# Ranks of edges in a graph network kernel: keys brought to all partitions by a transfer per group, two look-up banks, and picking and adding up a group later

**Profiler page.** The page is one execution under the profiler, slowest core; times in us unless marked ns, Lnnn a source line. Parts: engine busy times, 40 slices in busy tenths (PEclk is TensorE's granted clock), DMA queues, the critical chain, the costliest instruction groups (busy, mean ns, idle before and its releaser), DMA issues. The chain is left out here.

```text
span 9877.0 us, 63496 instructions
## 1 busy us (share of the span) xinstructions
PE 4786.1 (48%) x14448; PEld 1694.6 (17%) x14499; DVE 7738.4 (78%) x11138; ACT 4078.3 (41%) x5781; POOL 7207.3 (73%) x7431
## 2 busy tenths in 40 slices
PE   3347000007725777777288888888534444200002
PEld 2322000002212222222022222222211222100002
DVE  8997999668868888888388888888646767588872
ACT  0006444225504777777222222222124554477750
POOL 5777777767777777777677777777677777777767
PEclk6558555558956887887587777777667777655555
DMA  7324667544442333333211111111110111244432
GB/s 259 92 53 120 246 247 251 184 136 164 152 145 53 82 80 81 81 79 80 45 30 29 26 29 28 29 26 29 25 16 22 60 44 44 59 142 139 142 112 54
DMA packets 560372, 917.52 MB, mean 93 GB/s; under 512 B 233401, under 2 KB 418922, under 8 KB 509694
## 3 DMA queue, kind: packets, MB, share of 16 engines
q10 hardware_dynamic: 97032, 462.15, 12.3%
q1 hardware_dynamic: 228662, 294.79, 9.7%
q0 software_dynamic: 234304, 156.53, 9.5%
HBM read 505.87 MB, written 406.95 MB: 92 GB/s over the span
## 5 line engine op out<-in xcount | busy, mean ns | idle before, releaser
L1743 POOL DMA_INDIRECT hs<-tab_h,src_i x3136 | 2987.3, 953 | 1078.2 <-issue 952.0
L1337 POOL DMA_INDIRECT en<-tab_s,src_i x1568 | 1489.3, 950 | 559.6 <-issue 476.7
L2038 PE MATMUL tp_ps<-w_pair,x 128*128 128x512 f32 x1568 | 1142.9, 819 | 216.4 <-DVE prod_b L2176 216.1
L2461 POOL DMA_INDIRECT rows_src<-out_rows,pos x784 | 757.4, 966 | 239.0 <-issue 238.7
L2473 POOL DMA_INDIRECT hs<-tab_h,ptr x784 | 741.2, 945 | 239.0 <-issue 239.0
L839 PE MATMUL turn<-ident,tot 128*2 128x128 f32 x2 | 0.7, 374 | 1258.8 <-DVEq L875 1258.8
L1197 DVE SCALAR_TENSOR_TENSOR same<-row_ps,keys,same 128x384 bf16<-128x384 f32 (+2 forms) x1176 | 564.9, 480 | 28.0
L2173 DVE TENSOR_TENSOR prod_a<-tp_ps,zz 128x768 f32<-128x768 f32 x392 | 374.5, 955 | 268.8 <-PE tp_ps L2039 254.7
L1192 DVE SCALAR_TENSOR_TENSOR same<-row_ps,keys,before 128x128 bf16<-128x128 f32 x1568 | 440.0, 343 | 184.5 <-PE row_ps L1038 166.7
L806 DVE TENSOR_TENSOR_SCAN sheld<-skeep,sheld 128x1088 f32<-128x1088 f32 (+1 forms) x196 | 377.9, 1928 | 243.7 <-ACT sheld L798 243.4
L1078 PE MATMUL look_ps<-hot_lo_t,place 128*98 128x512 f32 x784 | 537.1, 773 | 0.0
(11 more groups left out here) (436 smaller groups left out, 13949.6 us busy)
## 6 DMA issues: line engine op xcount, KB each, us to landing
sums<-rows ACTq DMA_DIRECT2D x98, 1088.0 KB, 4.2
wide<-lh_rows SPq DMA_DIRECT2D x336, 256.0 KB
sums<-rows ACTq DMA_DIRECT2D x147, 512.0 KB
ev_rows<-zeros ACTq DMA_DIRECT2D x16, 3136.0 KB
raw<-ev_rows ACTq DMA_DIRECT2D x49, 1024.0 KB, 4.9
r<-in_edge_attr_2x ACTq DMA_DIRECT2D x49, 1024.0 KB
y_rows<-r ACTq DMA_DIRECT2D x49, 1024.0 KB
y<-y_rows SPq DMA_DIRECT2D x49, 1024.0 KB
```

What stands on the lines that cost most here:

```text
L1337: pool.indirect_dma_start(en[s][:, g, :], None, tab_s0, bass.IndirectOffsetOnAxis(ap=src_i[:, p * 2 * CH + g:p * 2 * CH + g + 1], axis=0)) ...
L1743: pool.indirect_dma_start(rows[k][:, g, :], None, tab_h, bass.IndirectOffsetOnAxis(ap=src_i[:, t * CH + g:t * CH + g + 1], axis=0)).then_i ...
L2038: nc.tensor.matmul(o, x2[k][:, a, b * EP:(b + 1) * EP], w3_cols, start=True, stop=False)
L2461: pool.indirect_dma_start(rows_src, bass.IndirectOffsetOnAxis(ap=pos2[s][:, g:g + 1], axis=0), out_rows[s][:, g, :], None).then_inc(sent_r ...
```

**Starting point.**

- time, median of 3 runs: 9876.78 us (9870.2 to 9880.85)
- time of the profiled execution: 9879.18 us, span 9877.0 us
- busy: DVE (VectorE): 7738.4 us, 78%
- busy: POOL (GpSimd): 7207.3 us, 73%
- busy: PE (TensorE): 4786.1 us, 48%
- busy: ACT (ScalarE): 4078.3 us, 41%
- row matmul `row_ps`, all 392: 709.7 to 4748.1 us of the span

**Task.**

```python
edge_index = jnp.stack([src, dst])          # dst is sorted, src is random
h = relu(layernorm(x)); x = x + L0(h, edge_attr3_2x32, src, dst, ...)   # attention by dst
h = relu(layernorm(x)); x = x + segment_sum(h[src], dst)
h = relu(layernorm(x)); x = x + L2(h, edge_index, edge_attr_4, edge_attr_8, ...)
h = relu(layernorm(x)); x = x + L3(h, edge_index, ...)                  # softmax and sum by SRC
```

**Patch.** The row of keys is no longer built on TensorE. For each group one transfer brings the group's 512 int32 keys from DRAM (`src_t`) to all 128 partitions, into one of four buffers `key_wide` (256 KB written), up to three groups ahead; VectorE reads it from SBUF where it read PSUM. The transfer of two key rows for each chunk, the matmul and its bank go away. The free bank becomes a second look-up bank, the look-up of group n no longer waits for the pick of group n-1 but for that of n-2, ScalarE picks group n-1 where it picked n, TensorE adds up group n-2 where it added up n-1, and `same` gets a third buffer. The result of a batch is taken out and turned back one step later, and GpSimd's hold in the second stage allows one group more.

```diff
--- before.py
+++ after.py
@@ -973,8 +973,7 @@
                 self.hot_lo = [sb(st, f"hot_lo{k}", [EP, CH, 128], BF16) for k in range(2)]
                 self.hot_hi = [sb(st, f"hot_hi{k}", [EP, CH, NB], BF16) for k in range(2)]
                 self.keys = [sb(st, f"keys{k}", [EP, CH]) for k in range(2)]
-                self.key_rows = [sb(st, f"key_rows{k}", [2, CH * EP], BF16) for k in range(2)]
-                self.parts = sb(st, "parts", [2, 1, EP], BF16)
+                self.key_wide = [sb(st, f"key_wide{n}", [EP, GR * EP], I32) for n in range(4)]
                 self.wide = [sb(st, f"wide{n}", [NP, 2, GR * EP], BF16)[:, :, :] for n in range(3)] if wide is None else wide
 ...
@@ -983,7 +982,7 @@
                 self.hot_lo_t = [sb(st, f"hot_lo_t{n}", [NP, GR * EP]) for n in range(2)]
                 self.hot_hi_t = [sb(st, f"hot_hi_t{n}", [NB, GR * EP], BF16) for n in range(2)]
 ...
-                self.same = [sb(st, f"same{n}", [EP, GR * EP], BF16) for n in range(2)]
+                self.same = [sb(st, f"same{n}", [EP, GR * EP], BF16) for n in range(3)]
                 self.part = [sb(st, f"part{n}", [NB, GR * EP]) for n in range(2)]
 ...
@@ -992,14 +991,13 @@
                 bank = ps(st, "count_bank", [NP, 512])
                 self.count_ps = bank[:, 0:GROUPS * NB].rearrange("p (q h) -> p q h", q=GROUPS)
                 self.back_ps = bank[:, 512 - GR * BATCH:].rearrange("p (g m) -> p g m", g=GR)
-                self.row_ps = ps(st, "row_ps", [EP, GR * EP])
-                self.look_ps = ps(st, "look_ps", [NB, GR * EP])
+                self.look_ps = [ps(st, f"look_ps{n}", [NB, GR * EP]) for n in range(2)]
                 self.pos_ps = ps(st, "pos_ps", [BATCH, GR * EP])
-                (self.ready, self.hots, self.widened, self.lifted, self.shown, self.placed, self.rowed, self.sames, self.looked,
+                (self.ready, self.hots, self.widened, self.lifted, self.shown, self.placed, self.sames, self.looked,
 ...
-                self.keys_in = [K.sem(f"keys_in{k}") for k in range(2)]
+                self.keys_in = [K.sem(f"keys_in{n}") for n in range(4)]
                 self.wide_in = [K.sem(f"wide_in{n}") for n in range(3)]
 
...
@@ -1010,17 +1008,6 @@
 
...
-            def fetch(self, eng, who, r):
-
-                K.wait(eng, who, self.rowed, GROUPS * (r - 1))
-                at = self.chunk(r) * CH * EP
-                eng.dma_start(self.key_rows[r % 2][:, :], lh_rows[:, at:at + CH * EP]).then_inc(self.keys_in[r % 2], 16)
-
-            def key_row(self, n):
-
-                r, q = divmod(n, GROUPS)
-                return self.key_rows[r % 2][:, q * GR * EP:(q + 1) * GR * EP]
 
             def widen(self, eng, who, n):
 
@@ -1029,13 +1016,12 @@
                 at = (self.chunk(r) * CH + q * GR) * EP
                 eng.dma_start(self.wide[n % 3], lh_rows[:, at:at + GR * EP].unsqueeze(0).to_broadcast([NP, 2, GR * EP])).then_inc(self.wide_in[n % 3], 16)
 
-            def row(self, pe, n):
-
+            def fetch(self, eng, who, n):
+
+                K.wait(eng, who, self.sames, n - 3)
                 r, q = divmod(n, GROUPS)
-                if q == 0:
-                    pe.wait_ge(self.keys_in[r % 2], 16 * (r // 2) + 16)
-                K.wait(pe, "pe", self.sames, n)
-                nc.tensor.matmul(self.row_ps[:, :], self.parts[:, 0, :], self.key_row(n), start=True, stop=True).then_inc(self.rowed, 1)
+                at = (self.chunk(r) * CH + q * GR) * EP
+                eng.dma_start(self.key_wide[n % 4][:, :], on_all(A["src_t"][at:at + GR * EP], EP)).then_inc(self.keys_in[n % 4], 16)
 
             def count(self, pe, r):
 
@@ -1055,7 +1041,7 @@
                 K.wait(pe, "pe", self.picked, n + 1)
                 nc.tensor.matmul(self.pos_ps[:, :], self.select[0:NB, at], self.part[n % 2][:, :], start=m == 0, stop=False)
                 K.wait(pe, "pe", self.sames, n + 1)
-                nc.tensor.matmul(self.pos_ps[:, :], self.selectb[:, at], self.same[n % 2][:, :], start=False, stop=last).then_inc(self.ranked, 1)
+                nc.tensor.matmul(self.pos_ps[:, :], self.selectb[:, at], self.same[n % 3][:, :], start=False, stop=last).then_inc(self.ranked, 1)
 
             def turn_back(self, pe, b, chunks):
 
@@ -1068,27 +1054,23 @@
 
                 pe.wait_ge(self.ready, 1)
                 self.count(pe, 0)
-                self.row(pe, 0)
 
             def group_pe(self, pe, n):
 
                 r, q = divmod(n, GROUPS)
-                more = n + 1 < self.groups
-                K.wait(pe, "pe", self.shown, n + 1, self.placed, (n + GROUPS - 1) // GROUPS, self.picked, n)
-                nc.tensor.matmul(self.look_ps[:, :], self.place[n % (2 * GROUPS)][:, :], self.hot_lo_t[n % 2][:, :], start=True, stop=False)
-                nc.tensor.matmul(self.look_ps[:, :], self.big[:, :], self.hot_hi_t[n % 2][:, :], start=False, stop=True).then_inc(self.looked, 1)
-                if n:
-                    self.add_up(pe, n - 1)
-                if q == 2:
-                    if r and self.ended(r - 1) is not None:
-                        self.turn_back(pe, self.ended(r - 1), r + 1)
-                    if r + 1 < self.chunks:
-                        self.count(pe, r + 1)
-                if more:
-                    self.row(pe, n + 1)
+                K.wait(pe, "pe", self.shown, n + 1, self.placed, (n + GROUPS - 1) // GROUPS, self.picked, n - 1)
+                nc.tensor.matmul(self.look_ps[n % 2][:, :], self.place[n % (2 * GROUPS)][:, :], self.hot_lo_t[n % 2][:, :], start=True, stop=False)
+                nc.tensor.matmul(self.look_ps[n % 2][:, :], self.big[:, :], self.hot_hi_t[n % 2][:, :], start=False, stop=True).then_inc(self.looked, 1)
+                if n > 1:
+                    self.add_up(pe, n - 2)
+                if q == 2 and r + 1 < self.chunks:
+                    self.count(pe, r + 1)
+                if q == 3 and r and self.ended(r - 1) is not None:
+                    self.turn_back(pe, self.ended(r - 1), r + 1)
 
             def end_pe(self, pe):
 
+                self.add_up(pe, self.groups - 2)
                 self.add_up(pe, self.groups - 1)
                 self.turn_back(pe, self.at[-1][0], self.chunks)
 
@@ -1105,7 +1087,7 @@
             def pick(self, act, n):
 
                 K.wait(act, "act", self.looked, n + 1, self.ranked, n - 1)
-                nc.scalar.activation(self.part[n % 2][:, :], self.look_ps[:, :], ACT.Relu, bias=self.minus_big[0:NB, 0:1]).then_inc(self.picked, 1)
+                nc.scalar.activation(self.part[n % 2][:, :], self.look_ps[n % 2][:, :], ACT.Relu, bias=self.minus_big[0:NB, 0:1]).then_inc(self.picked, 1)
 
             def take_pos(self, act, b, end):
 
@@ -1122,20 +1104,20 @@
                 r, q = divmod(n, GROUPS)
                 if n + 1 < self.groups:
                     self.lift(act, n + 1)
-                self.pick(act, n)
-                if q == 1 and r and self.ended(r - 1) is not None:
+                if n:
+                    self.pick(act, n - 1)
+                if q == 2 and r and self.ended(r - 1) is not None:
                     self.take_pos(act, self.ended(r - 1), r * GROUPS)
 
             def end_act(self, act):
 
+                self.pick(act, self.groups - 1)
                 self.take_pos(act, self.at[-1][0], self.groups)
 
 
 
             def start(self, c):
 
-                pair = node_of[0:2, 0:1].to_broadcast([2, EP])
-                c.link(nc.vector.tensor_scalar(self.parts[:, 0, :], pair, 127.0, 1.0, ALU.mult, ALU.add))
...
@@ -1179,22 +1161,23 @@
             def group_dve(self, dve, c, n):
 
                 r, q = divmod(n, GROUPS)
-                same, key = self.same[n % 2], self.keys[r % 2]
+                same, key = self.same[n % 3], self.keys[r % 2]
                 if q == 0:
                     if r:
                         dve.wait_ge(self.placed, r)
                     self.place_on(dve, c, r)
                     dve.wait_ge(self.hots, r + 1)
-                K.wait(dve, "dve", self.rowed, n + 1, self.ranked, n - 1)
+                K.wait(dve, "dve", self.keys_in[n % 4], 16 * (n // 4) + 16, self.ranked, n - 2)
+                rows = self.key_wide[n % 4]
 
                 def same_before(g):
                     at = slice(g * EP, (g + 1) * EP)
-                    return nc.vector.scalar_tensor_tensor(same[:, at], self.row_ps[:, at], key[:, q * GR + g:q * GR + g + 1], before[0:EP, 0:EP],
+                    return nc.vector.scalar_tensor_tensor(same[:, at], rows[:, at], key[:, q * GR + g:q * GR + g + 1], before[0:EP, 0:EP],
                                                           ALU.is_equal, ALU.mult)
 
                 def same_later(g):
                     ahead = same[:, (g + 1) * EP:]
-                    return nc.vector.scalar_tensor_tensor(ahead, self.row_ps[:, (g + 1) * EP:], key[:, q * GR + g:q * GR + g + 1], ahead,
```

(19 more changed lines are left out.)

**Effect.** The kernel needs nearly the same time, 0.35% more.

| | before | after |
|---|---|---|
| median | 9881.28 us (12 runs) | 9915.57 us (11 runs) |
| ratio to before | 1 | 1.0035, 95% interval 1.0025 to 1.0045 |
| span of the profiled execution | 9877.0 us | 9928.9 us |

The change made the kernel slower by 34 us.

A forecast was written before the change was run, and what follows sets the result against it. The prediction took GpSimd's gathers to pace the second stage's ranking and expected first-stage changes to be absorbed. It subtracted 3 us from 9877 for 9874 us, range 9850 to 9900, with chances 0.18 faster, 0.68 same, 0.14 slower.

The forecast's parts named there:

- GpSimd sets the pace in the second stage: Second stage's ranking: GpSimd issues one gather per 1.247 us and idles only 11 us beyond fixed 0.30 us gaps.
- The removed tie between TensorE and VectorE: Second stage: VectorE's 112.6 us of waiting for TensorE's row matmul become a longer wait for gathers.
- an earlier end of the ranking: First stage: gathers run to 2175.3 us, so starting the consuming loop earlier only lengthens its 179.8 us of waits.
- The 52 GB/s of added transfers: Broadcasts of 256 KB for 336 groups, 86 MB in 1660 us on top of 81 GB/s, should fit.
- gathers kept 1.25 us under all the loads seen here: Argument against slower gathers: their pace of 1.25 us had held under every load seen.
- the way to the other side: Transfers or VectorE's SBUF compares slow 1344 gathers by 3%, 50 us, giving 9927 us; chance of slower 0.14.
- the gain of 3 us: Second stage's path: of the 11 us that can be won, 3 us were counted.

**Why the prediction was wrong.**

The main cause of the 34 us: the change moved the row of keys from PSUM to SBUF, so VectorE's seven compares of each group had both tensor inputs in SBUF. Such a compare, begun some 0.1 us or more before GpSimd starts an indirect gather, holds the gather: it ends 0.82 us behind the end of the compare, where alone it takes 0.944 us. In the second stage, which GpSimd's 1568 gathers pace, 238 gathers were held by compares, none before; they lost 32.5 us together, and the stage grew by 29.0 us. With the row read from PSUM again and everything else of the change kept in that stage, the broadcast transfers too, the kernel took 0.9997 of the time before (0.9988 to 1.0006). With the kernel before changed only so that ScalarE copies the row to SBUF in that stage, it took 1.0046 (1.0032 to 1.0059), without one added transfer.

Point by point:

- *GpSimd sets the pace in the second stage, one gather per 1.247 us, with at most 11 us to win beyond the fixed gaps.* Right. After the change GpSimd still paces it, and the idle time per gather fell from 409.0 / 1327 = 0.308 to 397.8 / 1305 = 0.305 us, worth 5 us over 1568 gathers. Held time less this gain is 32.5 - 5 = 27.5 us, against 29.0 measured.
- *The removed tie between TensorE and VectorE turns into a longer wait for gathers.* Right: VectorE's 112.6 us of waiting for the row are gone, and ScalarE's wait for gathers went from 278.7 to 411.1 us.
- *In the first stage an earlier end of the ranking only lengthens the later waits.* Right. The loop behind the ranking began 50 us earlier (first refetch of rows at 924.6 against 974.4 us), its waits for gathered data grew from 179.8 to 237.8 us, and the stage ended at 2699.5 against 2699.7 us.
- *The 52 GB/s of added transfers fit.* Right: with the transfers kept, 134 GB/s in all, and VectorE reading PSUM, a gather took 944 ns.
- *"Against it stands that gathers kept 1.25 us under all the loads seen here."* This is the step that failed. Compares from SBUF that get in GpSimd's way were named, together with the transfers, as the way to the other side, priced at 3% or 50 us, and then set aside by this sentence. So the sum held the gain of 3 us and nothing for the loss. Measured, the loss is 1.8%: 394 gathers in 500 us instead of 401, 32.5 us over the stage, all of it behind compares and none from the transfers. And the sentence misread the kernel before, where gathers of the same form did not keep their length. In its third stage they averaged 961 ns. The first line has the third stage alone, the second the gathers of the second and third stages together, with their shortest, median and longest ns:

```profile
L1743 POOL DMA_INDIRECT hs<-tab_h,src_i x1534 | 1474.5, 961 | 557.1 <-issue 472.0 <-DVE zz L2142 75.1 <-PE tp_ps L2039 10.1
```

```profile
L1743 POOL DMA_INDIRECT hs<-tab_h,src_i x3136: 938/944/1338, 2818.6 to 7003.9; - x196
```

The longest, 1338 ns, is one of the third stage. Of the 94 gathers of that stage over 964 ns, 50 end within 15 ns of 0.82 us behind one of three VectorE instructions with two SBUF inputs (`hv<-hs,sh`, `cross<-res_p,sh`, `msg<-cross,res_q`), and 43 end 0.79 us behind a fourth (`zv<-hs,sh`). VectorE instructions of that stage with one input in PSUM held none: 550 gathers started with `prod_a<-tp_ps,zz` or `prod_b<-tp_ps,zv` in flight. In the second stage the compares (`row_ps` in PSUM) had held none of the 662 gathers that started with one in flight. The question to put was not whether gathers had been slow where the change acts, but what VectorE read where they had been slow.

The Trainium skill has this rule on its page "SBUF — State Buffer", section "Who interferes with whom": a DVE (VectorE) instruction with two SBUF inputs contends with a GpSimd instruction that reads SBUF, because its second input comes through the read interface that both share, and one with at most one SBUF input outside the 2-port modes (in which VectorE takes the shared pair too) does not. The traces here agree on both halves. With two SBUF inputs 238 gathers were held in the changed kernel, and 271 in the kernel before with the row copied to SBUF; with one, none in the kernel before, and one, by 24 ns, in the changed kernel with the row back in PSUM. By the same section of the Trainium skill the shared pair of ports is an exclusive lock, and the order of issue decides who blocks. The traces show one side of this. No gather was held by a compare that started behind it: of the gathers of the second stage that started with none in flight, only 3 were over 0.964 us long, in each of the five kernels. But no compare ran more than 0.07 us longer than the median of its shape, though the gather takes 0.944 us. The gathers read their indices from a tile in SBUF (`src_i`); that it is this read that is held was not tested by itself.

What stays open: the third stage took 21.5 us longer in the profiled execution of the changed kernel, 2277.6 against 2256.1 us, with no edit in it and with a lower granted clock of TensorE from 4970 to 5120 us (0.80 against 0.87). Its gathers were not the reason: they averaged 958 ns, against 961 before. With the row back in PSUM it took 2259.9 us, with the row copied to SBUF and no transfers 2262.5, and with the mask of the first compares in PSUM 2267.8. The profiled execution of the changed kernel was 9931 us against a median of 9916, so part of this belongs to the one execution. The second stage, 29.0 us longer in the profiled executions, makes up most of the 34.3 us between the medians; where the other 5 lie was not settled. With the row back in PSUM in the second stage the whole loss went, 9882.32 us beside 9885.86 of the kernel before.

**What to carry to other kernels.**

Where GpSimd's indirect transfers pace a stage, count for each VectorE instruction of that stage how many of its tensor inputs lie in SBUF; moving the only PSUM input to SBUF can cost more than the matmul that it saves, though the instruction itself gets no slower (483 against 480 ns). An idle bank or a busy TensorE that is off the path is no reason for such a move: the 0.43 us matmul removed here cost nothing. And look for a conflict in single lengths, shortest and longest, rather than in means: 2.2% on the mean gather (965 against 944 ns over the stage) was 15% of them (238 of 1568) held, by up to 0.43 us.

**What the runs showed of the hardware.**

- The hold is exact. A held gather ends 0.82 us behind the end of the compare that was in flight when it started, within 15 ns in 238 of 238 cases, 271 of 271 with the row in SBUF by ScalarE's copy, and 194 of 194 with the mask of the first compares in PSUM. A gather whose compare ends less than about 0.12 us behind its start is not lengthened (0.944 - 0.82).
- Being in flight is not enough. Of the gathers with over 0.15 us of a compare with two SBUF inputs ahead of them, all that started 0.1 us or more behind its start were held: 168 in the changed kernel, 202 with ScalarE's copy, 186 with the mask in PSUM. Of those that started less than 0.06 us behind it, 3 of 164, 9 of 171 and 0 of 48 were.
- The lost time is not proportional to the number of compares with two SBUF inputs. With the mask of four of the seven compares of each group moved to PSUM, the held time was 36.0 us where it had been 32.5.
- In the first stage the same compares held fewer gathers: 208 gathers from 700 to 960 us before, mean 0.943 us; 207 after, 18 of them over 0.964 us long, 1.3 us together. Nothing of that reached the end of the stage.
